# A mean over channel pairs on VectorE by a partition shuffle in place of fp32 matmuls on TensorE

**Profiler page.** How to read it: one execution, slowest core, us unless ns; L and a number is a source line. 1 busy time by engine, 2 the same in 40 slices (tenths; PEclk the granted TensorE clock), 3 DMA queues, 4 the chain that set the end, 5 groups by cost and what they waited for, 6 DMA issues and landing times.

```text
span 2001.2 us, 66822 instructions
## 1 busy us (share of the span) xinstructions
PE 1735.0 (87%) x28602; PEld 859.1 (43%) x28602; DVE 1549.3 (77%) x2552; ACT 1210.8 (61%) x1220; POOL 868.9 (43%) x538
## 2 busy tenths in 40 slices
PE   3999999999999999999999999999999973333333
PEld 2555555555555555555555555555555541000000
DVE  3688888888888888888888888888888775666666
ACT  2566666666666666666666666666666645666666
POOL 4455555555555555555555555555555540000000
PEclk9999999999999999999999999999999995555555
DMA  7244544444544444444444444445333135999999
GB/s 175 85 125 124 133 127 119 137 124 128 133 125 128 129 125 131 129 123 132 128 125 131 130 123 122 132 128 126 87 85 86 37 107 195 394 274 416 420 423 248
DMA packets 100596, 317.72 MB, mean 159 GB/s; under 512 B 11584, under 2 KB 45376, under 8 KB 87040
## 3 DMA queue, kind: packets, MB, share of 16 engines
q1 hardware_dynamic: 100352, 313.90, 53.2%
HBM read 191.69 MB, written 122.16 MB: 157 GB/s over the span
## 4 chain that ended last, share of the span: by engine, by line
PE 82%; DMA 11%; SPq 3%; DVE 2%; issue 1%; ACT 1%; POOL 0%; DVEq 0%; ACTq 0%; POOLq 0%
PE conv L477 76%; DMA MK<-mask_dram 10%; PE sums L501 3%; PE conv L555 1%; SPq L430 1%; PE stat L490 1%; DMA XA<-in_x 1%; SPq L416 1%; SPq L424 0%; DVE Y L969 0%; DMA MB<-mask_dram 0%; DVE S L969 0%; DVE MK L958 0%; ACT Y L673 0%; SPq L326 0%
## 5 line engine op out<-in xcount | busy, mean ns | idle before, releaser
L477 PE MATMUL conv<-XH,wst 64*64 64x496 f16 (+3 forms) x18432 | 1058.8, 378 | 2.5 <-DVE wst L899 2.5
L477 PEld LDWEIGHTS conv<-XH,wst 64*64 64x64 f16 x18432 | 531.7, 107 | 508.8 <-issue 53.6
L715 POOL TENSOR_TENSOR X<-X,H 128x1024 f32<-128x1024 f32 x128 | 360.7, 2818 | 609.9 <-DVE H L826 609.9
L477 PE MATMUL conv<-XL,wst 64*64 64x496 f16 (+3 forms) x9216 | 546.5, 378 | 0.3 <-issue 0.3
L477 PEld LDWEIGHTS conv<-XL,wst 64*64 64x64 f16 x9216 | 263.7, 107 | 222.9 <-issue 2.5
L590 ACT ACTIVATE F<-conv,both 128x1024 f32<-128x1024 f32 x128 | 154.3, 1205 | 313.7 <-PE conv L477 313.7
L600 ACT ACTIVATE S<-conv,both 128x1024 f32<-128x1024 f32 x128 | 154.3, 1205 | 312.1 <-PE conv L477 307.5
L555 PE MATMUL conv<-MK,spread 128*128 128x512 bf16 x256 | 120.8, 626 | 195.6 <-DVE MK L958 195.0
L842 DVE SCALAR_TENSOR_TENSOR Y<-MB,Y 128x1024 f32<-128x1024 bf16 x128 | 285.7, 2266 | 1.7 <-DMA MB<-mask_dram 1.7
L706 POOL TENSOR_TENSOR XL<-XN,XH 128x1024 f16<-128x1024 f32 x128 | 261.2, 2064 | 14.9 <-ACT XH L582 14.9
L722 POOL TENSOR_TENSOR pw<-ve,power 128x4 f32<-128x4 f32 x67 | 131.2, 1959 | 155.2 <-DVE ve L810 155.2
(11 more groups left out here) (110 smaller groups left out, 1247.0 us busy)
## 6 DMA issues: line engine op xcount, KB each, us to landing
X<-in_x SPq DMA_DIRECT2D x128, 512.0 KB, 6.6
x_dram<-X SPq DMA_DIRECT2D x52, 1024.0 KB, 5.9
X<-x_dram SPq DMA_DIRECT2D x46, 1024.0 KB, 9.5
XA<-in_x SPq DMA_DIRECT2D x128, 256.0 KB, 7.4
MB<-mask_dram SPq DMA_DIRECT2D x128, 256.0 KB, 4.1
out_dram<-Y SPq DMA_DIRECT2D x64, 512.0 KB, 7.2
out_dram<-F SPq DMA_DIRECT2D x32, 512.0 KB, 7.3
out_dram<-S SPq DMA_DIRECT2D x32, 512.0 KB, 7.3
```

Source lines behind the costliest of these rows:

```text
L477: last = mm(square(to)[:, top:bottom, left:right], wst[rows_of(from_half), TAPS * wpart + tap, outs], source.rearrange("p (a b) -> p a b", ...
L715: nc.gpsimd.tensor_tensor(at, at, pixels(H, h), ALU.add).then_inc(s["x1_ready"], 1)
```

**Timings so far.**

| | before |
|---|---|
| median of 3 runs | 2009.5 us (2007.85 to 2011.24) |
| profiled execution, time | 2002.98 us |
| profiled execution, span | 2001.2 us |
| PE busy | 1735.0 us (87%) |
| DVE busy | 1549.3 us (77%) |
| ACT busy | 1210.8 us (61%) |
| POOL busy | 868.9 us (43%) |
| chain that ended last | PE 82%, DMA 11%, SPq 3%, DVE 2% |

**Task.**

```python
def gn(v, G=32, eps=1e-5):                 # 64 channels, so a group is 2 neighbouring channels
    g = v.reshape(B, G, C // G, H, W)
    m, s = mean(g, axis=(2, 3, 4)), var(g, axis=(2, 3, 4))
    return ((g - m) / sqrt(s + eps)).reshape(v.shape)

# x: [256, 64, 32, 32] fp32 = 4 sequences of 64 steps
# layer 0: 3x3 convolution of gn(x) to 192 channels, gates f, i, h~ and a recurrence over the 64 steps
y = conv3x3(gn(x), conv_w) + conv_b
x = x + recurrence(y, h0)
# layer 1: masked batch norm of gn(x)
v = gn(x); mask = v.sum(axis=channel) != 0
x = x + where(mask, v / sqrt(var_of_masked(v) + 1e-3), v)    # and a rule for pixel (0, 0)
```

**Change tried.** The two matmuls, the matrix and the point in the convolution where they stood are taken out. VectorE halves `mv`, copies it with neighbouring partitions exchanged (`stream_shuffle`), and adds half of the copy to the halved values; the mean goes to `norm`, the averaged variance to `pv`, and `dm` is half the difference of the two means (its sign is the other one, and it is squared).

```diff
-    t[:, C_PAIR:C_PAIR + 128] = 0.5 * (p[:, None] // 2 == p[None] // 2)
...
+        hv = sb("hv", [128, 2 * TILES, 2])
+        other = sb("other", [128, 2 * TILES, 2])
+        pv = sb("pv", [128, 2 * TILES])
...
-            def unit(g, part, h, between=None):
+            def unit(g, part, h):
...
                 for n, (wpart, xpart, tap) in enumerate(PASSES):
-                    if between and n == AVERAGE_AT:
-                        between(g)
...
-            def average(g):
-
-                if not has_statistics(g):
-                    return
-                wait(pe, s["pairs_ready"], g.value(1, 3))
-                wait(pe, s["ve_ready"], g.value(1, 2))
-                mm(stat[:, 0:4 * TILES], const(C_PAIR, 128), mv[:, :, :].rearrange("p k m -> p (k m)"),
-                   start=True, stop=True).then_inc(s["pairs_done"], 1)
...
-                unit(g, 0, 1, between=average)
+                unit(g, 0, 1)
...
             def finish(g):
                 if not has_statistics(g):
                     return
-                wait(dve, s["pairs_done"], g.value(1, 3))
+                wait(dve, s["pairs_ready"], g.value(1, 3))
+                v.tensor_scalar(hv[:, :, :], mv[:, :, :], 0.5, None, ALU.mult)
+                v.stream_shuffle(other[:, :, :], mv[:, :, :], [n ^ 1 for n in range(32)]).then_inc(s["swapped"], 1)
+                wait(dve, s["swapped"], g.value(1, 3))
                 wait(dve, s["r_ready"], g.value(1, 2))
-                pair = stat[:, 0:4 * TILES].rearrange("p (k m) -> p m k", m=2)
-                v.tensor_copy(norm[:, 0, :], pair[:, 0, :])
-                v.tensor_tensor(dm[:, :], mv[:, :, 0], pair[:, 0, :], ALU.subtract).then_inc(s["link"], 1)
+                v.scalar_tensor_tensor(norm[:, 0, :], other[:, :, 0], 0.5, hv[:, :, 0], ALU.mult, ALU.add)
+                v.scalar_tensor_tensor(pv[:, :], other[:, :, 1], 0.5, hv[:, :, 1], ALU.mult, ALU.add)
+                v.scalar_tensor_tensor(dm[:, :], other[:, :, 0], 0.5, hv[:, :, 0], ALU.mult, ALU.subtract)\
+                    .then_inc(s["link"], 1)
                 wait(dve, s["link"], g.value(2, 5))
                 v.tensor_tensor(dm[:, :], dm[:, :], dm[:, :], ALU.mult).then_inc(s["link"], 1)
                 wait(dve, s["link"], g.value(2, 6))
-                v.scalar_tensor_tensor(ve[:, :], dm[:, :], GN_EPS, pair[:, 1, :], ALU.add, ALU.add)\
+                v.scalar_tensor_tensor(ve[:, :], dm[:, :], GN_EPS, pv[:, :], ALU.add, ALU.add)\
                     .then_inc(s["ve_ready"], 1)
```

More of the change, by code:

```diff
@@ L29 @@
 WSCALE = 4096.0
-AVERAGE_AT = 9
 TAP_ORDER = (4, 0, 1, 2, 3, 5, 6, 7, 8)
@@ L170, in preact_kernel @@
             xn_ready xh_ready xl_ready conv_done f_done hid_done g_ready fh_ready h_ready x1_ready
-            bn1_done bn2_done pairs_ready pairs_done link ve_ready power_done
+            bn1_done bn2_done pairs_ready swapped link ve_ready power_done
             columns r_ready y_ready sums_done mask_ready ym_ready sq_done stored
@@ L458, in _ @@
             pe.wait_ge(s["consts_in"], 16)
-            def unit(g, part, h, between=None):
+            def unit(g, part, h):
                 if not g.exists():
-                    if between:
-                        between(g)
                     return
```

**Effect.** The edit saved 1.3% of the run time.

| | before | after |
|---|---|---|
| median | 2008.67 us (4 runs, 2003.85 to 2011.24) | 1982.93 us (4 runs, 1978.42 to 1985.75) |
| ratio | | 0.9872, 95% interval 0.9844 to 0.9901 |
| span of the profiled execution | 2001.2 us | 1976.6 us |
| PE busy | 1735.0 us | 1705.3 us |
| DVE busy | 1549.3 us | 1635.2 us |

A forecast was written before the change was run, and what follows sets the result against it. The prediction took TensorE's stream, without slack in the long middle stretch, as the bound: 2009.5 - 26 = 1983 us, 1.3% faster, with the last 340 us left alone. Range 1977 to 1991 us; chance of faster by over 0.2%: 0.94.

The forecast's parts named there:

- 0.41 us per step on the path, 64 times, 26 us: TensorE's convolution stream: removing the averaging's two fp32 matmuls saves 0.41 us in each of 64 steps, 26 us.
- 0.32 us for the pair and 0.09 us for the switch: TensorE's stream: the 0.41 us per step split into 0.32 for two fp32 matmuls and 0.09 for switching.
- VectorE's idle time goes, the statistics come out earlier: VectorE's averaging: its 2.5 us idle per step awaiting TensorE's matmul goes, the added work fits there, statistics come earlier.
- The addition on VectorE is under 1 us a step: VectorE's averaging: halving, shuffle and one more operation add under 1 us per step, even with the shuffle at triple price.
- The strongest way to the other side, VectorE becoming the limit: Loop steps: shuffle or hand-over costs several us, VectorE delays TensorE; 1 us more per step gives about 2070; slower: 0.03.

**Why the prediction was right, and which steps of it missed.**

**The main cause.** TensorE set the time of every step of the loop: it was busy for all of 400 us in the middle of the kernel, and there the chain of work that ended last ran through it alone. The two small fp32 matmuls were put in that stream once a step. Taking them out shortened the step from 25.03 to 24.59 us and the whole convolution phase by 27.1 us. With the unused fp32 pair put back alone, and VectorE still averaging by the shuffle, the step was 25.03 us again and the kernel took 2004.47 us, ratio to before 0.9985 (0.9969 to 1.0001).

**"0.41 us per step on the path, 64 times, 26 us": right.** It was read by comparing two stretches of 72 convolution matmuls in the trace of before, one with the averaging behind it (4.32 us) and one without (3.91 us). The step became 0.44 us shorter, and the medians differ by 25.7 us. That the sum of 1983 us met the measured 1982.93 us this closely is luck: the single runs spread over 7.3 us, and in the two profiled executions the convolution phase gave 27.1 us, more than forecast, of which 2.5 us were lost ahead of it and behind it, where the prediction put nothing.

**"0.32 us for the pair and 0.09 us for the switch": wrong as a split.** With the unused pair issued twice in a step in place of once, the step grew by 0.22 us, not 0.32, and the kernel by 16.5 us, not 20. So about half of the 0.44 us is what a further pair costs, and the other half is paid once for going from the fp16 matmuls to fp32 and back; whether the type, the size of the matmul or the first weight load makes this half was not tested. The sum held because the change removed both parts together. Someone who had moved a second fp32 matmul next to the first would have been misled by the split.

**"VectorE's idle time goes, the statistics come out earlier": right, and worth nothing.** VectorE's wait of 40.7 us in 16 steps for the averaging went away. But with VectorE held back to the old moment, and without the pair, the kernel took 1983.03 us, the same as with the early hand-over. The 2.5 us a step were the largest of VectorE's waits and had no price: TensorE was busy for all of the 400 us with the early hand-over and with the late one.

**"The addition on VectorE is under 1 us a step": wrong.** The halving takes 1139 ns, the shuffle 153 and the operation for the variance 155, 1.45 us together. The prediction allowed a high price for the shuffle, which was as cheap as any small operation, and none for the plain multiplication. That multiplication starts while GpSimd subtracts two large tiles, and ends with it. Started later, it took 171 ns; with its output in PSUM, 170 ns. The Trainium skill, in "SBUF — State Buffer", section "Who interferes with whom", states that VectorE and GpSimd share a pair of SBUF ports as an exclusive lock, that a `tensor_scalar` can take the pair when its operands meet certain conditions, that an operation with two SBUF inputs contends with a GpSimd operation that reads SBUF, and that one with a single SBUF input outside those modes does not. The traces agree for four operations under GpSimd's subtraction: the halving from SBUF to SBUF waited, the same with its output in PSUM did not, the shuffle (160 ns) did not, and the squaring with two SBUF inputs then waited instead (492 ns in place of 162). They show that these operations wait for GpSimd's to end, and not the port itself. In one place they don't agree: in the changed kernel VectorE's `Tc` operation, with two SBUF inputs, began 0.3 to 0.6 us after the start of GpSimd's power (1.01 us) in all 16 steps and took its usual 1.22 us, so not every such overlap makes a wait. The miss did not move the time, since even so the statistics are ready 2.07 us after the end of the last `bn_aggr` in place of 3.17 us (both read in one step), and VectorE has idle time left (358.26 us busy of 400).

**The strongest way to the other side, VectorE becoming the limit: it did not come.** VectorE went from 83% to 90% busy in the middle of the kernel (331.92 and 358.26 us of 400), which leaves it about 2.6 us idle a step, and TensorE was busy for all of the 400 us.

**What to carry to other kernels.**

When one engine is busy throughout, the price of a small foreign operation in its stream is the difference between an interrupted and an uninterrupted stretch of that stream, start to start, times the number of steps. The operation's own duration misses what going over to it and back costs (here 0.32 us in the chain, of 0.44). An engine's largest wait can be worth nothing: before counting it, ask who on the bounding engine's path waits for what comes behind it. When small work is moved to VectorE, look at what GpSimd does at that moment, and at whether the operation reads and writes SBUF only, before pricing it by its neighbours.

**What the runs showed of the hardware.**

- At a granted clock of 1.00, an fp32 matmul of 128 x 128 by 8 columns (two records in the trace) amid fp16 matmuls of 64 x 64 cost 0.44 us a step, and a second one right behind it 0.22 us more.
- `stream_shuffle` of 128 x 8 fp32 values took 153 to 160 ns, and the loading of its mask 7 to 14 ns.
- A multiplication of 128 x 8 fp32 values from SBUF to SBUF took 171 ns with GpSimd idle and 1139 ns when it began about 1.1 us before the end of a GpSimd subtraction.
- GpSimd's power of 128 x 4 values had a mean of 2011 ns when it started behind the start of a large VectorE `tensor_tensor` (before) and of 1012 ns when it started ahead of that operation (after). With VectorE held back to the old moment and no pair in TensorE's stream it was 2007 ns again, and with the pair back and VectorE early 1012 ns, so it goes with the order of the two and not with the matmuls. GpSimd's own spans are rough, so the sizes are to be taken as such.

```profile
L722 POOL TENSOR_TENSOR pw<-ve,power 128x4 f32<-128x4 f32 x16 | 32.2, 2011 | 33.4 <-DVE ve L810 33.4
```

```profile
L710 POOL TENSOR_TENSOR pw<-ve,power 128x4 f32<-128x4 f32 x16 | 16.2, 1012 | 15.0 <-DVE ve L802 15.0
```

```profile
L723 POOL TENSOR_TENSOR pw<-ve,power 128x4 f32<-128x4 f32 x16 | 32.1, 2007 | 35.3 <-DVE ve L818 35.3
```

The first line is the group of the kernel before, the second that of the changed kernel, the third that of the run with VectorE held back, all for 700 to 1100 us. The overlap with `Tc` that made no wait, in one step of the changed kernel:

```profile
1036.67 1.01 POOL L710 TENSOR_TENSOR pw<-ve,power 128x4 f32<-128x4 f32 x1 [1.00 <-DVE ve L802]
1037.00 1.22 DVE L813 TENSOR_TENSOR Tc<-Tc,S 128x1024 f32<-128x1024 f32 x1 [0.41 <-ACT Tc L589]
```
